# Expert weights turned by DMA, and the mixing of a Perceiver layer's experts over three pairs of PSUM banks

## What was changed

Stage weights are cut before they are turned. GpSimd reads `wnat` in the order of the mix and writes the high half (8 casts of 128 columns) and the low half (8 subtractions of 128 columns) to `wcut`. SP then issues two DMA transposes per stage, of 128 x 1024 float16 each, into `whi` and `wlo`, which now lie in the room of the old `wcol`. TensorE's transposes of weights, ScalarE's copies of them, `wcol` and bank 4's use for them are gone. Stages 0 and 1 are cut and turned at the end of the state-space block: stage 1's weights are loaded into `zs` once the last `through` has read it, the cuts stand in `h2`, the first cut stands on GpSimd between the two powers of the layer norm.

The mix writes two of three pairs of banks (0 to 5) in rotation, and its order of steps changes. ScalarE copies pair 0 of every mix, VectorE pair 1. Applied rows have banks 6 and 7. The gate's block is dissolved: its instructions stand at the head of the main block.

```diff
@@ state_space, second block, sync / gpsimd
+            load_weights(sp, a, wnat0, room, 0)
             sp.wait_ge(gate_in, 16 * 7)
+            sp.wait_ge(y_ready, NG * TB)
+            load_weights(sp, a, wnat1, room, 1)
+            for st in range(2):
+                sp.wait_ge(ln.turned, 4 + 2 * st)
+                turn_weights(sp, room, wcut[st], st)
+            for st in range(2):
+                sp.wait_ge(room.whi_in[st], 16)
+                sp.wait_ge(room.wlo_in[st], 16)
...
             ln.pair_power(pool, slice(0, EARLY), 1)
+            pool.wait_ge(clipped, NG * (T + 1))
+            pool.wait_ge(room.wnat_in[0], 16)
+            cut_weights(pool, room, wnat0, wcut[0], 0)
             ln.pair_power(pool, slice(EARLY, NPAIR), 2)
-            pool.wait_ge(room.wnat_in, 16)
-            pool.wait_ge(ln.turned, 4)
-            first_columns(pool, wnat0, room.wcol[0], room.col_made)
+            pool.wait_ge(room.wnat_in[1], 16)
+            cut_weights(pool, room, wnat1, wcut[1], 1)
@@ new functions
+def cut_weights(pool, room, wnat, cut, st):
+
     nat = wnat.rearrange("p e (v q h a) -> p v h q e a", v=4, q=4, h=2)
+    hi, lo = (c.rearrange("p (v h q e a) -> p v h q e a", v=4, h=2, q=4, e=E) for c in cut)
+    for v in range(4):
+        for h in range(2):
+            pool.tensor_copy(hi[:, v, h], nat[:, v, h]).then_inc(room.hi_cut, 1)
+    pool.wait_ge(room.hi_cut, 8 * st + 8)
+    for v in range(4):
+        for h in range(2):
+            pool.tensor_tensor(lo[:, v, h], nat[:, v, h], hi[:, v, h], ALU.subtract).then_inc(room.lo_cut, 1)
+
+
+def turn_weights(sp, room, cut, st):
+    sp.wait_ge(room.hi_cut, 8 * st + 8)
+    sp.dma_start_transpose(room.whi[st % 2], cut[0]).then_inc(room.whi_in[st % 2], 16)
+    sp.wait_ge(room.lo_cut, 8 * st + 8)
+    sp.dma_start_transpose(room.wlo[st % 2], cut[1]).then_inc(room.wlo_in[st % 2], 16)
@@ experts
+        def cut(pool, st):
+            pool.wait_ge(room.wnat_in[st % 2], 16 * (st // 2 + 1))
+            if st >= 4:
+                pool.wait_ge(room.whi_in[st % 2], 16 * (st // 2))
+                pool.wait_ge(room.wlo_in[st % 2], 16 * (st // 2))
+            cut_weights(pool, room, wnat[st % 2], wcut[st % 2], st)
...
+        def mix_banks(n, pair):
+            return (2 * n + pair) % 3
 
         def apply_bank(n):
-            return bank(psum, 5 + n % 3)
+            return bank(psum, 6 + n % 2)
...
         @block.sync
         def _(sp):
+            for st in range(2, 4):
+                load_weights(sp, a, wnat[st % 2], room, st)
...
             for st in range(2, NST):
-                sp.wait_ge(col_made, 8 * (st - 1))
-                load_natural(sp, st)
+                for m in mixed:
+                    sp.wait_ge(m, 4 * (st - 1))
+                turn_weights(sp, room, wcut[st % 2], st)
+                if st + 2 < NST:
+                    load_weights(sp, a, wnat[st % 2], room, st + 2)
...
             def mix(st, v):
                 n = 4 * st + v
-                pe.wait_ge(lo_cut, 2 * st + v // 2 + 1)
+                if v == 0:
+                    pe.wait_ge(room.whi_in[st % 2], 16 * (st // 2 + 1))
+                    pe.wait_ge(room.wlo_in[st % 2], 16 * (st // 2 + 1))
...
                 def step(i, pair):
                     h, w, g = steps[i]
-                    for q in (2 * pair, 2 * pair + 1):
-                        r = slice(32 * q, 32 * q + 32)
-                        ins = pe.matmul(bank(psum, q)[:, 256 * h:256 * h + 256], w[st % 2][r, 2 * v + h, :],
+                    for q in range(2):
+                        r = slice(64 * pair + 32 * q, 64 * pair + 32 * q + 32)
+                        ins = pe.matmul(bank(psum, 2 * mix_banks(n, pair) + q)[:, 256 * h:256 * h + 256], w[st % 2][r, 2 * v + h, :],
...
-                early = 2 * (n % 2)
+                if n >= 2:
+                    pe.wait_ge(kept[1], n - 1)
+                step(0, 0)
                 if n:
-                    pe.wait_ge(kept_even, n)
-                for i in range(early):
-                    step(i, 0)
-                if n:
-                    pe.wait_ge(kept_odd, n)
+                    pe.wait_ge(kept[0], n)
                 for i in range(6):
-                    if i + early < 6:
-                        step(i + early, 0)
                     step(i, 1)
+                    if i < 5:
+                        step(i + 1, 0)
...
-                if r == 0 and G == 3:
-                    pe.wait_ge(h_kept, 4 * ob + 1)
+                if r == 0 and G >= 2:
+                    pe.wait_ge(h_kept, 4 * ob + G - 1)
                 elif r == 0 and ob:
-                    pe.wait_ge(added, 8 * (ob - 1) + 5 + G + 1)
+                    pe.wait_ge(added, 8 * (ob - 1) + 6 + G + 1)
...
                 if r == 0:
-                    if Q < 3:
-                        pe.wait_ge(h_kept, 4 * ob + Q + 2)
+                    if Q < 2:
+                        pe.wait_ge(h_kept, 4 * ob + Q + 3)
                     else:
-                        pe.wait_ge(added, 8 * ob + Q - 3 + 1)
+                        pe.wait_ge(added, 8 * ob + Q - 2 + 1)
...
             def keep_mixed(st, v):
 
-                pair = v % 2
-                act.wait_ge(mixed[pair], 4 * st + v + 1)
-                act.activation(mixed_out(st, 2 * v + pair), mixed_in(pair), ACT.Copy)\
-                   .then_inc(kept_odd if pair else kept_even, 1)
+                n = 4 * st + v
+                act.wait_ge(mixed[0], n + 1)
+                act.activation(mixed_out(st, 2 * v), mixed_in(n, 0), ACT.Copy).then_inc(kept[0], 1)
...
             def keep_mixed(st, v):
-                pair = 1 - v % 2
-                dve.wait_ge(mixed[pair], 4 * st + v + 1)
-                dve.tensor_copy(mixed_out(st, 2 * v + pair), mixed_in(pair)).then_inc(kept_odd if pair else kept_even, 1)
+                n = 4 * st + v
+                dve.wait_ge(mixed[1], n + 1)
+                dve.tensor_copy(mixed_out(st, 2 * v + 1), mixed_in(n, 1)).then_inc(kept[1], 1)
```

More of the change, by code:

```diff
@@ L162, in __init__ @@
         self.eb2r = full[:, 1024:1024 + C]
-        self.wnat_in, self.col_made = sem("wnat_first"), sem("col_made")
-        self.wcol = [full[:, 2048 + 1024 * n:3072 + 1024 * n].rearrange("p (u n) -> p u n", u=8) for n in range(2)]
+        self.hi_cut, self.lo_cut = sem("ff_hi_cut"), sem("ff_lo_cut")
+        self.wnat_in = [sem(f"wnat_in{n}") for n in range(2)]
+        self.whi_in, self.wlo_in = ([sem(f"w{half}_in{n}") for n in range(2)] for half in ("hi", "lo"))
+        self.whi, self.wlo = ([full[:, 2048 + 1024 * n + 512 * m:2560 + 1024 * n + 512 * m].bitcast(F16)
+                               .rearrange("p (u n) -> p u n", u=8) for n in range(2)] for m in range(2))
 class StateSpaceWeights:
@@ L1352, in state_space @@
         h2 = [sb(f"h2_{g}", [P, DI]) for g in range(NG)]
+        wcut = [[h2[2 * n + m][:, :].bitcast(F16) for m in range(2)] for n in range(2)]
         hs = [[sb(f"hs_{g}_{n}", [P, DI]) for n in range(2)] for g in range(NG)]
@@ L1632, in experts @@
         W2 = sb("W2", [P, T, C])
[L1633 to L1637, removed]
+        wnat = [sb(f"wnat{n}", [P, E, P])[:, :, :] for n in range(2)]
+        wcut = [[sb(f"w{half}{n}", [P, 8 * P], F16)[:, :] for half in ("hi", "lo")] for n in range(2)]
+        whi, wlo = room.whi, room.wlo
         hT = room.hT
@@ L1681, in cut @@
[L1681 to L1690, removed]
@@ L1692, in turn_weights @@
-        def turn_weights(pe, st, j):
-            n = 2 * st + j
-            pe.wait_ge(col_made, 8 * st + 4 * j + 4)
-            if n:
[L1696 to L1706, removed]
+        kept = [sem(f"mixed_kept{i}") for i in range(2)]
@@ L1806, in _ @@
         def _(pool):
-            make_columns(pool, 1)
-            for st in range(NST):
-                for j in range(2 if st else 0):
-                    cut(pool, st, j)
-                if st + 2 < NST:
-                    make_columns(pool, st + 2)
+            for m in range(2):
+                pool.tensor_copy(gW2w[:, m, :].rearrange("p (q e a) -> p q e a", q=4, e=E),
+                                 gW2[:, m, :][:, None, :, None].to_broadcast([P, 4, E, 4])).then_inc(wide, 1)
+            for st in range(2, NST):
+                cut(pool, st)
         @block.tensor
@@ L1876, in apply2 @@
                 if q == 0:
[L1877 to L1878 removed]
+                    for m in kept:
+                        pe.wait_ge(m, 16 * ob + 16)
                 if q % 4 == 0:
@@ L1902, in keep_clock @@
                               start=True, stop=True)
+            pe.wait_ge(wide, 2)
+            for m in range(2):
+                ins = pe.matmul(psG, gW2w[:, m, :], hs[:, m, :], start=(m == 0), stop=(m == 1))
+            ins.then_inc(g_mm, 1)
+            pe.wait_ge(g_step, 5)
             for half in range(2 * FT + 1):
@@ L1991, in gate_rows @@
                                   first[rows, 0:1], None, ALU.mult).then_inc(g_rows, 1)
```

(11 more changed lines are left out.)

108 lines of the change are left out of this document (21 added, 87 removed).

## The computation

```python
x = jnp.transpose(hidden_states, (1, 0, 2))      # 64 tokens, 32 batches, 256
h = jax.nn.relu(jnp.einsum('bsh,oh->bso', x, gW1) + gb1)
g = (jnp.einsum('bsh,eh->bse', h, gW2) + gb2).mean(axis=1)   # 64 x 8
W1 = jnp.einsum('be,eoi->boi', g, eW1)           # 64 x 1024 x 256
W2 = jnp.einsum('be,eoi->boi', g, eW2)           # 64 x 256 x 1024
b1, b2 = g @ eb1, g @ eb2
y = jax.nn.relu(jnp.einsum('bsi,boi->bso', x, W1) + b1[:, None, :])
y = jnp.einsum('bsi,boi->bso', y, W2) + b2[:, None, :]
```

## Baseline

| | |
|---|---|
| median of 3 runs | 2604.76 us (2600.94 to 2606.59) |
| the profiled execution, its span | 2605.3 us |
| first mix begins | 2280.6 us |
| last mixes end, last rows applied | 2588 us, 2598.7 us |
| PE, DVE, ACT, POOL busy over the whole span | 95%, 68%, 46%, 69% |
| DMA engines' busy share in 2401 to 2439 us | 0.21 |

### Profiler output for the unedited kernel

One profiled execution on the slowest core, in us unless ns is written; L12 is line 12 of the kernel. 1 busy time (PEld: TensorE's weight loads), 2 busy tenths in 40 slices (PEclk: granted clock), 3 DMA queues, 4 the chain that ended last, 5 costly groups with the idle time before them and its releaser, 6 DMA issues. The chain is left out here.

```text
span 2605.3 us, 59585 instructions
## 1 busy us (share of the span) xinstructions
PE 2463.5 (95%) x23988; PEld 1541.3 (59%) x23988; DVE 1761.7 (68%) x3205; ACT 1201.7 (46%) x2037; POOL 1798.6 (69%) x1483
## 2 busy tenths in 40 slices
PE   5999999999999999999999999999987788899998
PEld 3666666666666666666666666666544122366665
DVE  5766666666666666666666666666666899766665
ACT  3343343344434334443434344343346788556665
POOL 5877777877777777777777777777511688565553
PEclk8999999999999999999999999999999899999999
DMA  7899989989999898999999999999840000021221
GB/s 207 178 183 184 185 180 174 194 173 187 179 187 179 177 193 171 187 179 185 182 188 183 177 189 178 183 183 188 172 99 1 21 1 1 14 74 55 60 59 43
DMA packets 1061619, 373.42 MB, mean 143 GB/s; under 512 B 983936, under 2 KB 1031680, under 8 KB 1061216
## 3 DMA queue, kind: packets, MB, share of 16 engines
q1 hardware_dynamic: 1061344, 369.61, 70.1%
HBM read 122.02 MB, written 4.19 MB: 48 GB/s over the span
## 5 line engine op out<-in xcount | busy, mean ns | idle before, releaser
L570 PE MATMUL psum<-yN,hT 128*128 128x384 f16 (+1 forms) x3328 | 838.2, 327 | 10.4 <-DMA lT<-xT 6.5
L571 PE MATMUL psum<-yN,lT 128*128 128x192 f16 (+1 forms) x3328 | 815.9, 246 | 0.0
L553 PE MATMUL psum<-yT,Q 128*128 128x512 f16 (+2 forms) x4096 | 744.8, 334 | 0.0
L553 PEld LDWEIGHTS psum<-yT,Q 128*128 128x128 f16 x4096 | 377.2, 97 | 374.3 <-issue 87.7
L509 POOL TENSOR_TENSOR pl<-prob,ph 128x1601 f16<-128x1601 f32 x128 | 414.3, 3237 | 222.5 <-DVE ph L852 222.5
L843 DVE TENSOR_REDUCE mx<-psum 128x1 f32<-128x801 f32 (+1 forms) x512 | 500.5, 988 | 88.9 <-PE psum L553 83.7
L509 POOL TENSOR_TENSOR xT<-xT 128x1601 f16<-128x1601 f32 x128 | 413.5, 3231 | 175.4 <-DVE xT L852 130.0
L570 PEld LDWEIGHTS psum<-yN,hT 128*128 128x128 f16 (+1 forms) x3328 | 325.7, 98 | 219.4 <-issue 13.6
L730 ACT ACTIVATE xT<-psum,nb 128x1601 f32<-128x1601 f32 x128 | 204.4, 1597 | 509.8 <-DVE nb L845 505.6
L730 ACT ACTIVATE prob<-psum,nb 128x1601 f32<-128x1601 f32 x128 | 204.4, 1597 | 508.6 <-DVE nb L845 504.4
L571 PEld LDWEIGHTS psum<-yN,lT 128*128 128x128 f16 (+1 forms) x3328 | 326.3, 98 | 6.2
(11 more groups left out here) (195 smaller groups left out, 3348.3 us busy)
## 6 DMA issues: line engine op xcount, KB each, us to landing
stage<-in_ctxN SPq DMA_DIRECT2D x96, 384.0 KB
wnat<-in_WF SPq DMA_DIRECT2D x31, 512.0 KB, 4.2
stage<-in_ctxT SPq DMA_DIRECT2D x32, 400.5 KB
stage<-in_ctxT SPq DMA_DIRECT2D x64, 200.2 KB
stage<-in_ctxT SPq DMA_DIRECT2D x32, 400.0 KB
stage<-in_ctxT SPq DMA_DIRECT2D x64, 200.0 KB
OT<-Oh SPq DMA_TRANSPOSE x256, 2.8
Q<-in_WkS SPq DMA_DIRECT2D x8, 256.0 KB, 7.6
```

Source lines behind the costliest of these rows:

```text
L553: ins = pe.matmul(psS[:, lo:hi], Q[p % 2][:, q, b, tt * P:(tt + 1) * P], yT[b][:, y, lo:hi], start=False, stop=(n == 3))
L570: pe.matmul(psO[:, 0:2 * CTX], hT[G % 2][0:k, n, :], yN[b][0:k, n, :], start=(n == 0), stop=False)
L571: ins = pe.matmul(psO[:, 0:CTX], lT[G % 2][0:k, n, :], yN[b][0:k, n, 0:CTX], start=False, stop=(n == JN - 1))
```

## On the chip

The changed kernel takes 2564.05 us (median of 4 runs, 2559.65 to 2565.34); the kernel before, run beside it, 2603.78 (2600.94 to 2606.59). The profiled execution spans 2557.9 us against 2605.3, 47.4 less, of which 5.8 us are not the change's: the state-space scan, whose code is the same, began its last step on VectorE at 2234.7 instead of 2240.5. In the eleven kernels run afterwards that mark lies anywhere from 2232.6 to 2241.3.

What follows compares the result with a forecast made beforehand. It took mixing as bound by a chain of waits leaving TensorE for a copy in every second mix, with open weight transposes in the others. 2605.3 - 2.6 - 3.1 - 27.8 + 0.3 = 2572.1 us; range 2541 to 2593.

Steps and rivals of the forecast that it cites:

- Start: Up to the first mix: a block boundary and stage 0's cutting disappear, first mix at 2278.0 instead of 2280.63, saving 2.6 us.
- first case: Gate products on VectorE before the first mix: both take 0.41 us, so the mix begins at 2277.6.
- Worth nothing: Cutting stages 0 and 1 ahead, beside the normalisation: no gain; if the cover fails, at most some 5 us lost.
- First half-block: First half of mixing, 20.6 us before: VectorE runs without pauses and sets 17.5 us, saving 3.1.
- W1 halves: Half-blocks that apply rows of W1: 17.6 us against 19.77, 2.2 less each; the last saves 1.2.
- the loop: Mix, ScalarE's copy, TensorE's resuming: 0.81 + 1.03 + 0.14 = 1.98 us a mix, deciding most of the eight steps.
- W2 halves: Half-blocks that apply rows of W2: 16.9 us against 18.53, 1.6 less in each of 7.
- step 1: Second step of the W2 half: 2.35 us, two relu copies of 0.6 making ScalarE's next mixed copy 0.37 late.
- rival (b): ScalarE's order decides mixing: 8 copies of 0.6 us a block each delay a mix; 2607 us, no change; chance 0.06.
- Rival (a): TensorE alone decides mixing: steps of 1.88 and 1.77 us, 2546 us in all; chance 0.18.
- rival (c): DMA queue decides: each stage's mix waits for the low half's transpose, 14.1 us a stage, 2734 us; chance 0.08.
- Two banks for applied rows: Applied rows lose a bank: covered except in the tail, 0.3 us lost there; 9 us if cover failed everywhere.

Runs made afterwards that it cites:

- the cut moved: Two runs of the changed kernel, GpSimd's first cut put after the layer norm's second power, or split around it: 2561.31 us (ratio 0.984) and 2561.42 us (0.9841).
- warmed kernel: 11 unused TensorE matmuls, 3 before and 8 after the gate's product, added to the changed kernel with its first cut split: 2558.78 us, ratio 0.9841.
- shortened copy: Changed kernel, but from stage 4 on ScalarE copies only 512 of the 1024 columns of its pair: 2555.01 us, ratio 0.9818.

## Looking back

### Why the prediction was right, and where its terms were off

**Start, forecast 2.6 us less, first mix at 2278.0; measured 1.2 less.** It began at 2273.62, but the scan had ended 5.8 us earlier. The gate's products came as the first case of the forecast had them:

```profile
2272.80 0.42 DVE L1953 TENSOR_TENSOR Gbd<-ghi,first 128x256 f16<-128x256 f16 x1
2273.14 0.42 DVE L1953 TENSOR_TENSOR Gbd<-glo,first 128x256 f16<-128x256 f16 x1
2273.62 1.47 PE L1779 MATMUL psum<-Gbd,Q 32*128 32x256 f16 x24 [1.66 <-DVE Gbd L1953]
```

Both 0.42 us, where the first had been 1.26 beside GpSimd's subtraction. The Trainium skill (SBUF — State Buffer, "SBUF: two separate sides") has the two engines exclude each other on a shared port pair; the trace agrees here. Where VectorE's normalisation rows lie beside GpSimd's casts no such exclusion is seen: alone, rows begin 0.32 us apart and casts 0.24; together both begin 0.32 apart, less than the sum, and VectorE loses nothing. Beside the subtractions VectorE's rows begin 0.43 to 0.50 apart. The step of the start that failed is "Worth nothing" for the cutting of stages 0 and 1 ahead. GpSimd had the time, as said, but its subtractions cost VectorE 0.4 us there, and with the slower matmuls behind them the start 1.6 to 2.1 us (37.3 and 36.8 against 38.9 with the cut moved).

**First half-block, forecast 17.5 us; measured 17.4** (2273.62 to 2291.05), by luck. The forecast had VectorE run without a pause and decide the half. The chain of the kernel after holds no VectorE between these two marks: it goes through two mixes at a lowered clock, which the forecast had not considered, then through ScalarE's copy, mix and the unused matmuls (L1852):

```profile
2273.62 1.47 PE psum L1779 x20
...
2276.48 1.40 PE psum L1779 x24
...
2280.20 1.03 ACT W L1887
...
2282.10 1.20 PE psum L1852 x10
```

In the warmed kernel, where the first mixes ran at full clock, the chain does go through VectorE from 2279.9 us on, and the half takes 16.2.

**Mixing.** The forecast took 27.8 us off the halves; with the first half's 3.1 that makes 30.9, and 39.4 were measured. The W1 halves come out as forecast: the first seven take, in order, 18.97, 17.35, 17.96, 17.36, 17.35, 17.74 and 17.36 us, a mean of 17.7 against 17.6, and save 15.2 us where 15.4 were forecast. (The longest holds stalls of 0.56 and 0.28 us that the chain calls issue, at 2297.79 and 2307.31.) That agreement is partly luck as well: the forecast had the loop decide five of the eight steps at 1.98 and priced a step with a turn at 2.4, and they are 1.87 to 1.95 and 2.46 to 2.53. What the forecast lacked is in the W2 halves: 15.74 or 15.75 us against 16.9 in six of them, and 16.81 in the first, which makes the rows of the second biases too and was longer before as well (19.56 against 18.53). They save 19.5 us where 11.2 were forecast, 8.3 more. Between the marks the change gave 41.6 us against 33.2 in the forecast; the start's 1.4 less and the tail's 1.3 more cancel. Of the 8 us between 2572 and the measured median, 1.5 are that the kernel before ran faster beside it (2603.78) than in the forecast's base. Step by step in the half from 2411.05: step 0 1.79 (forecast 1.98); step 1 1.92 (2.35); steps 2 to 6 together 9.32 (9.9); step 7 2.72 (2.67).

**The mis-sized term is the loop.** "1.98 us a mix, whatever TensorE does in between" was 0.81 + 1.03 + 0.14. In the open it is 0.80 + 1.03 + 0.05 = 1.88 (2393.70 to 2395.58 in the chain above), and in the W2 half 0.83 + 1.02, as the timeline of the kernel after has it:

```profile
2384.36 1.02 ACT L1887 ACTIVATE W<-psum 128x1024 f32<-128x1024 f32 x1 [0.83 <-PE psum L1779]
...
2386.22 1.02 ACT L1887 ACTIVATE W<-psum 128x1024 f32<-128x1024 f32 x1 [0.83 <-PE psum L1779]
```

The time lies within the forecast's own range of 2560 to 2586, but not by that range's reason, a loop of 1.9 to 2.05.

The 0.14 was no slip of one row. The chain of the kernel before has it all eight times that TensorE resumes behind ScalarE's copy, once in each block:

```profile
2418.96 1.03 ACT W L1933
2419.99 0.14 issue
```

But it belongs to the old mix. With the rotation it is 0.04 or 0.05 in every chain, behind ScalarE's copies and VectorE's; with the DMA turn and the old banks it is 0.04 or 0.05 in most places and 0.14 in twelve. What in the old order costs the 0.09 was not tried. Step 1 was overrated for another reason: two relu copies, 0.60 each in their rows, begin 0.47 apart and together take 1.08 us:

```profile
2411.86 1.02 ACT L1887 ACTIVATE W<-psum 128x1024 f32<-128x1024 f32 x1
2412.78 1.08 ACT L1897 ACTIVATE Q<-psum 128x512 f32<-128x512 f32 x2
2413.73 1.04 ACT L1887 ACTIVATE W<-psum 128x1024 f32<-128x1024 f32 x1
```

ScalarE's copies overlap by 0.1 us here, so ScalarE's row of three takes 1.87 us and not 2.23. With that rival (b), ScalarE's order, is out: its eight copies a block delay nothing by more than 0.07 us.

**Rival (a), TensorE alone, was half right.** In the chain the W1 half has one open wait, at its second mix; a step is 0.77 or 0.84 for the mix and 1.11 for two quads. With the loop at 1.85 that is what must be, since TensorE's own 1.88 is longer. The 0.84 are mixes in which TensorE still waits a little: with the shortened copy they are 0.77, the open wait is 0.43 us shorter, and the half takes 16.79, its own work. The rival's 16.0 us for this half had left the two turns out, 2 x 0.54; with them it is 17.1, near the 17.35. In the W2 half it was wrong, by 0.09 a step, as the shortened copy shows (1.77).

**The DMA queue, rival (c).** It was far from deciding. Of the two transposes' rows by source line, the kernel after:

```profile
L1660 SPq DMA_TRANSPOSE Q<-whi x30: 1232/1256/2034, 2282.2 to 2524.7; - x30
```

```profile
L1662 SPq DMA_TRANSPOSE Q<-wlo x30: 1267/1340/2172, 2283.6 to 2526.0; - x30
...
DMA to landing us min/median/max: 3.1/4.1/5.1
```

1.3 + 4.1 us, 5.4 where 6 were forecast, and 2.0 + 5.1 = 7.1 with the longest of each, in a stage of 8.3. The share of 0.66 is 5.5 us a stage (forecast 5.6). GpSimd's 128-column operations were 297 and 430 ns (forecast 300 and 440), from the groups by line:

```profile
L1655 POOL TENSOR_TENSOR wlo<-wnat,whi 128x128 f16<-128x128 f32 x225 | 88.4, 430 | 2.3
...
L1651 POOL CAST whi<-wnat 128x128 f16<-128x128 f32 x224 | 55.3, 297 | 86.3 <-DMA wnat<-in_WF 86.3
```

GpSimd waits 86 us for loads, which costs nothing: no mix waits for a DMA.

**Two banks for applied rows,** forecast 0.3 in the tail and none elsewhere. Elsewhere none (experiment). In the tail the 128 matmuls of the last W2 take 7.83 us instead of 7.11 (so do they with two banks and with three under the old banks for mixing), because TensorE now waits for an addition to free a bank:

```profile
2545.20 7.83 PE L1844 MATMUL psum<-W,Q 128*32 128x256 f32 x128
...
2547.94 0.68 PEld L1844 LDWEIGHTS psum<-W,Q 128*32 128x32 f32 x16 [0.18 <-DVE X L1926]
```

That is 0.7 where the forecast had looked only at the first group's relu copy. The tail is 1.0 us shorter all the same: from the last mix's start to the last addition's end it is 12.9 us against 12.1, but from there to the end of the span 4.1 against 5.9, where only stores are left. SP's rows show where these come from. In both kernels its 16 stores begin 7.0 us after the last mix's start and go out some 0.49 us apart; before, one gap between two of them is 1.6 us instead:

```profile
2547.91 7.75 SPq L1755 DMA_DIRECT2D out<-X  x16
```

```profile
2594.25 8.80 SPq L1802 DMA_DIRECT2D out<-X  x16
```

At that pace the later additions delay no store by much. What made SP's one gap was not tried.

### What to carry to other kernels

Between two engines that hand a buffer back and forth, work out the loop (the producer's part, the copy, the resuming) and TensorE's own work for each kind of step separately, and let the longer one decide kind by kind; here they differed by 0.1 us or less, and each decided in another half. The spacing of copies is to be read from distances between starts and not from durations, and a resuming time that every row of the old kernel shows need not hold once the order of instructions changes: 0.13 us too much in a loop (0.09 of it the resuming), and 0.3 in one step, were 8 us in the sum. A term that comes out right is no proof of its path; ask the chain. Moving work "into cover" has to be priced on the neighbours of the engine that it moves to, not only on that engine's free time.

### What the runs showed that was not expected

- Full DMA engines cost nothing that the times show: with 25 blocks a stage their share was 1.01, median landings were 4.6 us instead of 3.4 and 4.3, and the ratio was 0.9847 against 0.9843 and 0.9846.
- What GpSimd and VectorE cost each other depends on the instruction: eight casts took 2.59 us beside the normalisation and 1.96 when split off from it, without slowing VectorE's rows; the subtractions behind them slowed VectorE's last three rows, so that eleven took 4.04 us and not 3.64.
- TensorE stops at times while mixing for 0.2 to 1.7 us with no releaser in the profile. The kernel after has three such stops from its first mix on, 0.56, 0.28 and 0.19 us; the split, warmed kernel 1.02 and 0.87; the one with more blocks 1.71 and 1.17 beside two small ones. The thirteen traces have 0.4 to 3.3 us of them each; the kernel before has a single one of 0.65. The cause is open.
- The same code ahead of the change ended between 2232.6 and 2241.3 us in thirteen traces. Differences of single traces' spans below some 9 us say nothing without a mark inside the trace.
